# Two decoder layers on eight cores: the relative-bias table's copies moved between engines and in time

## The edit

Before, ScalarE and VectorE each made half of each bf16 copy, at v0 of batch 0 and at q1 of batch 1, and VectorE took the far value off each half of the table at xn of either batch. Now VectorE makes the whole first copy, at zT of batch 0. The second half of the table is loaded after the stacks of batch 1's unit 0, and GpSimd does everything for it at k1hi of batch 1, in four waited copies. The identity matrix has a load and a semaphore of its own, so TensorE's start waits for it alone; the waits for the other constants move to the places where they are used (ScalarE: zT; GpSimd: after the first powers; TensorE: the first row maximum).

```diff
-BIAS_AT = {item: n for n, item in enumerate(i for i in ORDER if i[0] == "xn")}
-COPIED_AT = {("v0", 0): 0, ("q1", 1): 1}
+NEAR_TABLE_AT, BF16_TABLE_AT, SECOND_TABLES_AT = ("xn", 0), ("zT", 0), ("k1hi", 1)
...
-        CONST = [(ident, eye), (col, cols), (rowc, rows), (identb, eye_b), (causal, causal_t)]
+        CONST = [(col, cols), (rowc, rows), (identb, eye_b), (causal, causal_t)]
...
-        def copy_bias(engine, half):
-            engine.wait_ge(sem["bias_exp"], half + 1)
-            i = int(engine is nc.scalar)
-            for key_half in range(2):
-                dst = biasR[64 * i:64 * i + 64, 4 * half:4 * half + 4, key_half]
-                src = biasT[64 * key_half:64 * key_half + 64].rearrange("p (n i) c -> p n i c", i=2)\
-                    [:, 4 * half:4 * half + 4, i]
-                last = engine.activation(dst, src, ACT.Copy) if i else engine.tensor_copy(dst, src)
-            return last
+        def copy_bias(engine, half, i, key_half):
+            dst = biasR[64 * i:64 * i + 64, 4 * half:4 * half + 4, key_half]
+            src = biasT[64 * key_half:64 * key_half + 64].rearrange("p (n i) c -> p n i c", i=2)\
+                [:, 4 * half:4 * half + 4, i]
+            return engine.tensor_copy(dst, src)
+
+        def above_far(engine, half):
+            heads = slice(half * H // 2, (half + 1) * H // 2)
+            engine.wait_ge(sem[f"rel{half}_in"], 16)
+            engine.wait_ge(sem["minus_far"], 1)
+            return engine.tensor_tensor(biasT[:, heads], biasT[:, heads],
+                                        minus_far[:, heads].unsqueeze(2).broadcast_to((128, H // 2, 256)), ALU.add)
...
@@ sync
+            load([(ident, eye)], "ident_in")
             load(CONST, "const_in")
...
-            load_bias(1)
...
                     load_stack(b, 0, 1)
+                    if b == BATCHES - 1:
+                        load_bias(1)
@@ tensor
-            pe.wait_ge(sem["const_in"], 16 * len(CONST))
+            pe.wait_ge(sem["ident_in"], 16)
...
                         if u == 0:
-                            pe.wait_ge(sem["bias_max"], 2)
+                            pe.wait_ge(sem["const_in"], 16 * len(CONST))
+                            pe.wait_ge(sem["bias_max0"], 1)
                         elif u == 3:
-                            pe.wait_ge(sem["bias_max"], 4)
+                            pe.wait_ge(sem["bias_max1"], 4)
@@ scalar
-            act.wait_ge(sem["const_in"], 16 * len(CONST))
...
-                if item in COPIED_AT:
-                    copy_bias(nc.scalar, COPIED_AT[item]).then_inc(sem["bias_max"], 1)
...
                 elif kind == "zT":
+                    act.wait_ge(sem["const_in"], 16 * len(CONST))
@@ vector
-                if item in COPIED_AT:
-                    copy_bias(nc.vector, COPIED_AT[item]).then_inc(sem["bias_max"], 1)
+                if item == BF16_TABLE_AT:
+                    dve.wait_ge(sem["bias_exp"], 1)
+                    for i in range(2):
+                        for key_half in range(2):
+                            last = copy_bias(nc.vector, 0, i, key_half)
+                    last.then_inc(sem["bias_max0"], 1)
...
                 elif kind == "xn":
...
-                    above_far(BIAS_AT[item])
+                    if item == NEAR_TABLE_AT:
+                        above_far(nc.vector, 0).then_inc(sem["bias_near"], 1)
@@ gpsimd
-            pool.wait_ge(sem["const_in"], 16 * len(CONST))
-            unfused(nc.gpsimd, "pool")
-            pool.tensor_scalar(minus_far[:], col[:, 11:11 + H], -1.0, None, ALU.mult).then_inc(sem["minus_far"], 1)
...
                     power(S[2], S[1], -0.5).then_inc(e["rstd"], 1)
+                    if b == 0:
+                        pool.wait_ge(sem["const_in"], 16 * len(CONST))
+                        unfused(nc.gpsimd, "pool")
+                        pool.tensor_scalar(minus_far[:], col[:, 11:11 + H], -1.0, None, ALU.mult)\
+                            .then_inc(sem["minus_far"], 1)
...
-                elif item in BIAS_AT:
-                    causal_bias(BIAS_AT[item])
+                elif item == NEAR_TABLE_AT:
+                    pool.wait_ge(sem["bias_near"], 1)
+                    causal_bias(0).then_inc(sem["bias_exp"], 1)
...
+                    if item == SECOND_TABLES_AT:
+                        step(above_far(nc.gpsimd, 1))
+                        causal_bias(1).then_inc(sem["bias_exp"], 1)
+                        pool.wait_ge(sem["bias_exp"], 2)
+                        for i in range(2):
+                            for key_half in range(2):
+                                copy_bias(nc.gpsimd, 1, i, key_half).then_inc(sem["bias_max1"], 1)
+                                pool.wait_ge(sem["bias_max1"], 2 * i + key_half + 1)
```

More of the change, by code:

```diff
@@ L209 @@
                  *(f"weights{n}" for n in range(PLACES_OF_WEIGHTS)), "masked", "minus_far", "bias_near", "dve",
-                 "pool", "const_in", "w0_in", "w1_in", "rope_in", "rel0_in", "rel1_in", "moe0_in", "layer1_in", "built", "cleared",
-                 "bias_max", "bias_exp", "ones"]
+                 "pool", "ident_in", "const_in", "w0_in", "w1_in", "rope_in", "rel0_in", "rel1_in", "moe0_in", "layer1_in", "built", "cleared",
+                 "bias_max0", "bias_max1", "bias_exp", "ones"]
 def tokens_flat(t):
@@ L1059, in normalise @@
                 return last
[L1061 to L1068, removed]
             for item in ORDER:
@@ L1341, in causal_bias @@
                 heads = slice(half * H // 2, (half + 1) * H // 2)
-                pool.wait_ge(sem["bias_near"], half + 1)
                 near = biasT[:, heads, 0:128]
-                pool.affine_select(near, near, [[0, H // 2], [1, 128]], ALU.is_ge, MASKED, base=0,
-                                   channel_multiplier=-1).then_inc(sem["bias_exp"], 1)
+                return pool.affine_select(near, near, [[0, H // 2], [1, 128]], ALU.is_ge, MASKED, base=0,
+                                          channel_multiplier=-1)
             def parts(e, dst, mid, lo, rest):
```

## The computation

```python
def _L0_attn_ref(x, Wq, Wk, Wv, Wo, rel, ln_gamma, ln_beta):   # 16 heads of 8, T = 512
    xn = _layernorm(x, ln_gamma, ln_beta)
    q = proj(Wq) / math.sqrt(DH); k = proj(Wk); v = proj(Wv)
    scores = jnp.einsum('bhid,bhjd->bhij', q, k)
    dist = jnp.clip(i[:, None] - i[None, :], 0, MAX_REL)       # MAX_REL = 128
    scores = scores + rel[:, dist][None]
    scores = jnp.where(causal[None, None], scores, -jnp.inf)
    attn = jax.nn.softmax(scores, axis=-1)
    y = jnp.einsum('bhij,bhjd->bhid', attn, v)
    ...
    return x0 + y @ Wo.T
...
xn = _layernorm(x, axis=-1)
x = x + _L0_attn_ref(xn, ...) + _L0_ffn_ref(xn, ...)
xn = _layernorm(x, axis=-1)
x = x + _L1_attn_ref(xn, ...) + _L1_ffn_ref(xn, ...)
```

## The kernel as it stood

| | before |
|---|---|
| median of 3 runs | 492.45 us (492.09 to 494.06) |
| the profiled execution's own time | 493.49 us |
| its span on the slowest core | 491.3 us (all cores: 484.2 to 491.3) |
| busy PE, DVE, ACT, POOL | 88%, 67%, 54%, 28% |
| load of one half of biasT | 1024 KB, 10.0 us from issue to landing (median of 2) |
| POOL 128x512 f32 tensor_tensor (L1447) | 1269 ns |
| busy from 80 to 100 us: PE, DVE, ACT, POOL | 11.69, 19.49, 7.46, 0.00 us of 20 |

### Profiler output for the unedited kernel

How to read it: one execution, slowest core, us unless ns; L and a number is a source line. 1 busy time by engine, 2 the same in 40 slices (tenths; PEclk the granted TensorE clock), 3 DMA queues, 4 the chain that set the end, 5 groups by cost and what they waited for, 6 DMA issues and landing times.

```text
span 491.3 us, 8466 instructions; the slowest of 8 cores (484.2 to 491.3 us)
## 1 busy us (share of the span) xinstructions
PE 431.2 (88%) x3074; PEld 187.1 (38%) x3082; DVE 331.4 (67%) x595; ACT 264.4 (54%) x386; POOL 137.2 (28%) x222
## 2 busy tenths in 40 slices
PE   3698867578989899999999969999999999989992
PEld 3454533323444544544444444334343323222121
DVE  2798698978787875663656367678768676766132
ACT  2753234267877675544255335422122787879972
POOL 4356550002243340200220322573333313030011
PEclk9976658879999999999999987999999999999998
DMA  7765638830503000000000351767052100000000
GB/s 201 257 190 148 179 90 242 299 67 3 110 24 66 3 4 0 2 3 0 0 1 0 129 129 38 197 212 159 21 178 87 51 17 1 2 1 1 3 21 21
DMA packets 30512, 38.81 MB, mean 79 GB/s; under 512 B 3516, under 2 KB 24896, under 8 KB 29568
## 3 DMA queue, kind: packets, MB, share of 16 engines
q1 hardware_dynamic: 29416, 37.76, 27.4%
q10 hardware_dynamic: 1056, 0.52, 0.4%
HBM read 27.98 MB, written 10.09 MB: 77 GB/s over the span
## 4 chain that ended last, share of the span: by engine, by line
PE 43%; issue 6%; ACT 5%; DVE 5%; POOL 4%; DMA 3%; SPq 0%; POOLq 0%; DVEq 0%; ACTq 0%
PE PS L621 7%; PE PS L815 5%; PE PS L740 4%; PE PS L595 4%; PE PS L752 4%; PE PS L804 4%; PE PS L805 3%; PE PS L568 3%; ACT probs L935 3%; DVE nmax L1120 2%; PE PS L552 2%; PE PS L707 1%; PE PS L547 1%; PE PS L773 1%; DMA kst<-scratch_parts 1%
## 5 line engine op out<-in xcount | busy, mean ns | idle before, releaser
L1120 DVE TENSOR_REDUCE nmax<-PS 128x2 f32<-128x1024 f32 (+3 forms) x152 | 171.8, 1162 | 32.1 <-PE PS L582 16.0
L935 ACT ACTIVATE probs<-PS 128x1024 f32<-128x1024 f32 (+1 forms) x160 | 143.0, 940 | 56.0 <-DVE PS L1137 38.1
L568 PE MATMUL PS<-kst,qst 48*128 48x512 bf16 (+3 forms) x384 | 64.5, 356 | 17.3 <-ACT probs L935 7.7
L595 PE MATMUL PS<-qst,kst 50*128 50x512 bf16 (+3 forms) x384 | 55.9, 342 | 7.7 <-ACT probs L935 3.5
L621 PE MATMUL PS<-probs,vb 128*9 128x512 f32 (+3 forms) x512 | 55.1, 514 | 2.5 <-ACT probs L935 1.5
L1430 POOL TENSOR_SCALAR_AFFINE_SELECT probs<-probs 128x256 f32<-128x256 f32 x64 | 25.2, 407 | 83.4 <-ACT probs L935 82.8
L1324 POOL TENSOR_TENSOR st<-st,const 128x4 f32<-128x4 f32 x34 | 23.6, 706 | 75.6 <-ACT zb L948 49.1
L1137 DVE TENSOR_TENSOR PS<-PS,biasT 128x512 f32<-128x512 f32 x64 | 36.6, 623 | 12.0 <-PE PS L595 11.9
L568 PEld LDWEIGHTS PS<-kst,qst 48*128 48x128 bf16 x384 | 19.8, 97 | 57.7 <-issue 16.7
L595 PEld LDWEIGHTS PS<-qst,kst 50*128 50x128 bf16 x384 | 15.3, 95 | 59.6 <-issue 20.5
L1447 POOL TENSOR_TENSOR t<-t,biasT 128x512 f32<-128x512 f32 x22 | 27.8, 1269 | 35.5 <-DVE t L1298 25.7
(11 more groups left out here) (255 smaller groups left out, 598.9 us busy)
## 6 DMA issues: line engine op xcount, KB each, us to landing
biasT<-scratch_weights SPq DMA_DIRECT2D x64, 128.0 KB, 3.2
qst<-scratch_parts SPq DMA_DIRECT2D x24, 192.0 KB, 3.5
kst<-scratch_parts SPq DMA_DIRECT2D x24, 192.0 KB, 4.8
biasT<-in_rel_t SPq DMA_DIRECT2D x2, 1024.0 KB, 10.0
scratch_parts<-q SPq DMA_DIRECT2D x5, 384.0 KB, 3.4
scratch_parts<-k SPq DMA_DIRECT2D x5, 384.0 KB, 2.6
scratch_parts<-q SPq DMA_DIRECT2D x5, 256.0 KB, 3.0
scratch_parts<-k SPq DMA_DIRECT2D x5, 256.0 KB, 2.3
```

Source lines behind the costliest of these rows:

```text
L568: mm = nc.tensor.matmul(PS[:, place + i, c - keys:c], stack_of(m.qst, i)[:, s, hl // 2, qt * 128:(qt + 1) * 128], stack_of(m.kst, i)[:, s, ...
L595: mm = nc.tensor.matmul(PS[:, ring + i, c:c + T - q0], stack_of(m.kst, i, ROWS + MAX_PARTS)[:, u % 2, hl // 2, kt * 128:(kt + 1) * 128], s ...
L935: act.activation(probs[:, n % 4, :, 0:w], PS[:, r:r + 2, 0:w], ACT.Exp, scale=1.0 if a == 0 else RSQ8).then_inc(free, 2)
L1120: dve.tensor_reduce(m.nmax[:, s, qt].rearrange("p (n i) -> p i n", i=2) [:, :, heads[0] // 2:heads[-1] // 2 + 1], PS[:, place:place + 2, 0 ...
```

## On the chip

The kernel now needs 0.97% more time.

The changed kernel took 497.35 us (median of 5 runs, 496.7 to 498.81) where the kernel before took 492.69 us beside it: a ratio of 1.0097, interval 1.0083 to 1.0111. It is slower by 1%, about 4.8 us, and the time lies above the forecast range of 488.9 to 493.4 us.

The account below looks back on a forecast made before the run. Chain delivery was taken to bound the first 45 us, then VectorE's row maxima. The second stage's 1.5 to 2 us less 0.5 us gave about 1.3 us: 492.45 to 491.1 us, range 488.9 to 493.4.

Parts of the forecast that it names:

- GpSimd's wait for the constants goes: At the front, GpSimd starts the first layer norm's powers without waiting until 7.94 us for constants, about 2.2 us sooner.
- four table copies now stand ahead of the first residual: On VectorE at the front, four 0.69 us copies (2.76 us) move the first residual from 16.99 to near 18.6 us.
- The second batch about 0.5 us later: At the front, the table copies and the second batch's powers were put at a net delay of about 0.5 us.
- the second stage gives 1.5 to 2 us: Without ScalarE's 2.12 us and VectorE's 1.38 us of copies, the key projection at 40.64 us starts 1.5 to 2 us earlier.
- the row maxima begin 1 to 1.5 us earlier: VectorE's row maxima, back to back from about 45 us, begin 1 to 1.5 us earlier and keep that shift.
- The load lands around 45 us among the stacks: The 1 MB load of the table's second half lands around 45 us among the stack transfers; no time was charged.
- The second table on GpSimd is hidden: GpSimd's 5 us add, 1.1 us select and about 10 us of copies cost nothing, within its 41.23 us idle.
- The strongest way to the other side: Front copies and the load among stacks push both batches 2 to 3 us back: about 494.0 us; no separate chance.

## Review

### Why the prediction was wrong

The main cause of the slowdown is one GpSimd instruction. The change gives GpSimd the addition that takes the value for far keys off the second half of the table, a tensor_tensor of 128 x 2048 that runs for 3.60 us. While it runs, a small VectorE operation on SBUF alone stands still: a cast of 32 columns took 3.29 us instead of 0.96 us, or the subtraction behind it 3.54 us instead of 1.20 us. VectorE has no slack there (busy for 7.88 of the 8 us from 68 to 76 us on core 5 of the kernel before), so the stretch around it, from this cast to the next of its kind, grew by 2.4 us in the median of the cores (2.0 to 3.7 us), from 22.9 to 23.2 us to 24.9 to 26.6 us. With that instruction left out, the ratio to the kernel before fell from 1.0097 to 1.0017; cut into four pieces it fell to 1.0027; with the load early in both kernels, leaving it out took the ratio from 1.0058 to 0.9999. The second and smaller cause is the load of the table's second half, 1 MB, put behind the transfers of the second batch's key stack: with the load alone put back early, the ratio was 1.0058. With the load early and the addition in four pieces, and nothing left out, the kernel took 492.45 us against 493.15 us before, ratio 0.9990 (0.9973 to 1.0008).

The Trainium skill, "SBUF — State Buffer", section "Who interferes with whom", says that VectorE and GpSimd share a pair of SBUF ports, that a VectorE cast in its two-port mode, or a VectorE operation with two SBUF inputs beside a GpSimd operation that reads SBUF, is blocked fully until the running instruction ends, and that a reduction is not. The trace agrees: the cast and the two-input subtraction are held to the end of the addition, and the reductions of 1024 columns from PSUM kept their 1.22 us beside GpSimd's select and, with the addition in pieces, beside the addition. In which mode the cast ran, no run shows.

Point by point:

- **GpSimd's wait for the constants goes, but does not reach the end, as four table copies now stand ahead of the first residual.** Right in kind. The first powers start at 5.81 us in the median of the cores, 7.90 us before. The residual is 2.5 us later in the median (16.29 and 18.82 us), where 1.6 us was forecast.
- **The second batch about 0.5 us later.** Too small. Its first residual is 0.95 us later in the median of the cores, and 1.4 us on core 5, the changed kernel's slowest.
- **Without the second half's copies the second stage gives 1.5 to 2 us, and the row maxima begin 1 to 1.5 us earlier.** This failed. From the second batch's first residual to the key's rope product it takes 10.4 us on every core of the changed kernel and took 11.5 us on four cores before, with the matmuls between equally fast: taking the copies away gave 1.1 us. (Two more cores took 11.8 and 11.9 us before; on the last two, with 13.0 and 13.3 us, these matmuls ran at the lower clock.) And the sum followed only compute engines. The next maxima need the second batch's key stack, which is a transfer. Before, TensorE came to it at about the time it landed; on six cores it already sat idle for 1.08 to 1.46 us in front of it. Now the transfer is issued later (39.8 us instead of 38.3 us in the median) and all cores wait, 4.89 us on the slowest. The first matmul with this stack starts 2.8 us later in the median (43.8 and 46.6 us), and even with the load early and GpSimd's addition left out it starts 1.2 us later, at 45.0 us, and the kernel ends at 0.9999 of the kernel before. An earlier consumer of a transfer that is not earlier gains nothing.
- **The load lands around 45 us among the stacks.** The place was right, and no term was put on it. With the load issued at 41.12 us, right behind the stack's transfers, these took 5.8 us to land in the median on core 5, and 4.6 us before; with the load put back early they took 4.6 us again. In the whole kernel putting it back is worth 0.0039 of the ratio, 1.9 us, with all else as changed, 0.0037 with the addition in pieces (from 1.0027 to 0.9990), and 0.0018 with the addition left out (from 1.0017 to 0.9999), of which only the last is within the noise of the two ratios.
- **The second table on GpSimd is hidden, since GpSimd is idle for 41.23 us.** This is the step that failed most. The durations were on the safe side (5, 1.1 and 10 us were estimated, 3.60, 1.10 and 4.33 us measured), and on core 5 the profile shows no engine waiting for this new work by a semaphore. But idle time of an engine was taken as proof that its work is free. What the runs show in its place: one 3.60 us instruction held VectorE, and was worth 2.9 to 3.9 us of the time. The hint was in the trace of before: on core 5 the same cast took 0.96 us at 69.31 us beside a 1.26 us GpSimd addition, and 0.18 us at its three other places.
- **The strongest way to the other side, 494.0 us through the copies and the load.** It had the load, which is the smaller part, and missed the held operation. The copies at the front are no loss in the end: they stay in the kernel with the load early and the addition left out, which is at 0.9999.

What stays open: taking the addition out is worth 3.9 us with the late load and 2.9 us with the early load (3.4 us in pieces, with either; each with 1.0 to 1.3 us of uncertainty, an estimate from the intervals of the two ratios), while the held stretch shows 2.4 us in the median. So up to 1.5 us is not located. One candidate is TensorE's clock after the longer idle. Windows of core 5 (length, TensorE's busy time and instructions, granted clock, DMA share, GB/s), before and changed:

```profile
75.90:85.90 10.00, 7.80 (x110) 0.91 0.98 311
```

```profile
80.00:90.00 10.00, 8.36 (x110) 0.83 1.00 322
```

The first window is 4.1 us earlier, as the changed kernel is 4.1 us late there, so both hold the same work: the clock is granted at 0.83 instead of 0.91, and the same matmuls take 0.56 us more. On this core that cost VectorE nothing: it is 4.09 us late at the reduction that starts at 81.57 us (77.48 us before) and 4.10 us late at the next small cast. On the two cores whose stretch grew by over 3.5 us it may have: on core 4 VectorE waits 0.60 us for matmuls at 88.95 us, with the clock granted at 0.71 from 84 to 88 us. No run isolated it, so this is not shown.

### What to carry to other kernels

Work on an idle engine is free only if its instructions do not stop the busy one: before moving work to GpSimd, look for small VectorE operations on SBUF that already last several times their usual duration beside a GpSimd instruction, and cut long GpSimd instructions into pieces near such places. Before counting time saved ahead of a matmul, check when each of its inputs lands, transfers included: idle time that the profile calls "issue" can end just after a landing. A large load put between a stack's transfers and their use should be priced, even where its own consumer is far away.

### What the runs showed of the hardware that was not expected

- A VectorE cast of 128 x 32 and a subtraction of the same size, 0.18 and 0.19 us alone, lasted 3.29 and 3.54 us beside a GpSimd tensor_tensor of 3.60 us, 1.03 us beside an affine_select of 1.10 us, and 0.73 us where the addition came in four waited pieces. It is the running instruction's end that frees VectorE.
- The GpSimd addition with a broadcast operand took 3.60 us for 2048 columns, 1.8 ns each, where a tensor_tensor of two full operands takes 1.27 us for 512, 2.5 ns each. VectorE takes 2.29 us for the same addition. GpSimd's copy of 64 x 1024 to bf16 took 1.08 us (4.33 us for four), VectorE's 0.70 us (2.79 us for four).
- Beside the 1 MB load, the 192 KB stack transfer took up to 6.4 us to land instead of 4.7 us, though it had been issued before the load.
